# Weight-slab loads shared between the queues of SyncE and ScalarE in a local-attention and feed-forward kernel

## The edit

The issuing engine of the weight slabs is changed: by the parity of the step for the q/k, v and `w2` slabs and for the q/k slabs of stage 3, by a pattern of three for the v slabs of stage 3, and for `w1` every gate slab goes to ScalarE while the value slab stays on SyncE. The activations `xnT` of stage 3, which were shared already, swap queues. Buffers, sizes and the order of the computation are the same.

```diff
@@ phase2_A
-                S.dma("sp", slw[:, 0:c1 - c0],
+                S.dma("sp" if kc % 2 == 0 else "act", slw[:, 0:c1 - c0],
...
-            S.dma("sp", slv[:], dr["wqks"][l, kc * 128:(kc + 1) * 128, 1024:1536],
+            S.dma("sp" if kc % 2 == 0 else "act", slv[:], dr["wqks"][l, kc * 128:(kc + 1) * 128, 1024:1536],
@@ phase2_C
             S.dma("sp", sla[:].rearrange("p (kc f) -> p kc f", kc=8)[:, :, 0:wk],
                   src[:, :, k * 128:k * 128 + wk],
                   reads=[dbuf["w1s"]], writes=[slab])
-            S.dma("sp", slg[:].rearrange("p (kc f) -> p kc f", kc=8)[:, :, 0:wk],
+            S.dma("act", slg[:].rearrange("p (kc f) -> p kc f", kc=8)[:, :, 0:wk],
                   src[:, :, HID + k * 128:HID + k * 128 + wk],
                   reads=[dbuf["w1s"]], writes=[slgb])
...
-            S.dma("sp", sl2[0:wk, :], dr["w2s"][l, fk * 128:fk * 128 + wk, :],
+            S.dma("sp" if fk % 2 == 0 else "act", sl2[0:wk, :], dr["w2s"][l, fk * 128:fk * 128 + wk, :],
@@ stage 3
-            S.dma("sp" if kc % 2 else "act", xnT[kc][0][:],
+            S.dma(("sp", "act")[kc % 2], xnT[kc][0][:],
...
-                S.dma("sp", slw[:], dr["wqs"][kc * 128:(kc + 1) * 128,
+                S.dma("sp" if kc % 2 == 0 else "act", slw[:], dr["wqs"][kc * 128:(kc + 1) * 128,
...
-                S.dma("sp", slv[:], dr["wqs"][kc * 128:(kc + 1) * 128, 2048:3072],
+                S.dma(("act", "sp", "act")[kc % 3], slv[:], dr["wqs"][kc * 128:(kc + 1) * 128, 2048:3072],
```

## The program it belongs to

```python
x = L0_attn_x                                  # (8, 4096, 1024) float32
xn = _layernorm(x)
# banded attention without softmax on xn, then a layer norm
q, k, v = split(xn @ W_qkv + b_qkv, 3)         # W_qkv (1024, 3072)
s = _layer_norm(band(q k^T / scale) v)         # band of 256 tokens
# two layers of windowed attention and gated feed-forward on xn
for l in range(2):
    h = shift_token(y)
    q, k, v = split(h @ wqkv[l], 3)            # wqkv (1024, 1536), 8 heads of 64
    q, k = rotary_xpos(l2norm(q) * qs, l2norm(k) * ks)
    y = y + local_attention(q, k, v) @ wo[l]   # window 512, looks one window back
    h = layer_norm(shift_token(y))
    a, g = split(h @ w1[l] + b1[l], 2)         # w1 (1024, 5460)
    y = y + (a * gelu(g)) @ w2[l] + b2[l]      # w2 (2730, 1024)
out = x + s * silu(y)
```

## Baseline

| what | before |
|---|---|
| measured time, median of 2 runs | 8050.5 us (8007.05 to 8093.95) |
| profiled execution, its own time | 8023.2 us |
| its span on the slowest core | 8021.4 us |
| TensorE matmul busy | 4639.4 us (58%) |
| VectorE busy | 2096.7 us (26%) |
| ScalarE busy | 1642.8 us (20%) |
| GpSimd busy | 804.2 us (10%) |
| mean granted TensorE clock, cores 0 to 3 / 4 to 7 | 0.765 to 0.766 / 0.753 to 0.754 |
| matmuls of the first feed-forward product (L865 + L869) | 2255.1 us busy |
| matmuls of the second (L888) | 672.6 us busy, idle before them until the slab came 175.0 us |

### One profiled run, no edit

How to read it: one execution, slowest core, us unless ns; L and a number is a source line. 1 busy time by engine, 2 the same in 40 slices (tenths; PEclk the granted TensorE clock), 3 DMA queues, 4 the chain that set the end, 5 groups by cost and what they waited for, 6 DMA issues and landing times.

```text
span 8021.4 us, 66372 instructions; the slowest of 8 cores (7970.7 to 8021.4 us)
## 1 busy us (share of the span) xinstructions
PE 4639.4 (58%) x16148; PEld 1684.0 (21%) x16434; DVE 2096.7 (26%) x3347; ACT 1642.8 (20%) x3014; POOL 804.2 (10%) x747
## 2 busy tenths in 40 slices
PE   0015555555677777776555555576666767545544
PEld 0001111111122222222111111122222222222221
DVE  1123444334311111111343444511111110121122
ACT  0012222222211111111222222211111111223232
POOL 1011000110000000001100000000111000010111
PEclk9996666666678877887666666688888888767766
DMA  9951000000133333432000000033333443322322
GB/s 128 123 124 35 24 22 22 23 23 11 37 83 84 86 85 87 89 87 75 29 25 21 21 21 20 2 88 84 84 84 84 88 88 94 94 88 85 95 84 79
DMA packets 967439, 522.92 MB, mean 65 GB/s; under 512 B 759734, under 2 KB 882712, under 8 KB 964416
## 3 DMA queue, kind: packets, MB, share of 16 engines
q1 hardware_dynamic: 942720, 423.70, 21.8%
q0 software_dynamic: 5920, 57.20, 5.5%
q10 hardware_dynamic: 18432, 37.76, 1.5%
HBM read 541.56 MB, written 71.29 MB: 76 GB/s over the span
## 4 chain that ended last, share of the span: by engine, by line
PE 40%; DMA 15%; DVE 14%; ACT 9%; issue 9%; POOL 7%; another core or an unknown queue 4%; SPq 1%; ACTq 1%; DVEq 0%; POOLq 0%
PE ps_f L869 6%; DMA w2sl<-w2s 5%; DMA w1sl<-w1s 5%; PE ps_f L744 5%; PE ps_f L865 5%; DVE rl L751 5%; PE ps_f L888 5%; PE ps L1111 3%; PE ps_f L668 3%; ACT pT L733 3%; PE ps_f L719 2%; POOL tmp L844 2%; PE ps_f L693 2%; PE ps_f L782 2%
## 5 line engine op out<-in xcount | busy, mean ns | idle before, releaser
L865 PE MATMUL ps_f<-h2n,w1sl 128*128 128x512 bf16 (+1 forms) x2704 | 1102.1, 408 | 313.1 <-DVE h2n L847 276.6
L869 PE MATMUL ps_f<-h2n,w1sl 128*128 128x512 bf16 (+1 forms) x2816 | 1153.0, 409 | 149.1 <-DMA w1sl<-w1s 73.4
L888 PE MATMUL ps_f<-ffn,w2sl 128*128 128x512 bf16 (+1 forms) x2752 | 672.6, 391 | 186.7 <-DMA w2sl<-w2s 175.0
L733 ACT ACTIVATE pT<-ps_f,neg_m,rk_all 128x128 bf16<-128x128 f32 (+1 forms) x960 | 521.5, 616 | 982.8 <-DVE ps_f L727 939.7
L719 PE MATMUL ps_f<-qT,kT 64*128 64x128 bf16 (+1 forms) x960 | 336.4, 416 | 501.4 <-ACT pT L733 493.7
L877 DVE SCALAR_TENSOR_TENSOR ffn<-ps_f,b1a_col,gel 128x512 bf16<-128x512 f32 x352 | 264.2, 750 | 1222.5 <-ACT gel L873 1174.0
L873 ACT ACTIVATE gel<-ps_f,b1g_col 128x512 bf16<-128x512 f32 x352 | 241.8, 687 | 1190.9 <-PE ps_f L869 1190.7
L1111 PE MATMUL ps<-p3xnT,p3ws 128*128 128x512 bf16 x1007 | 311.8, 464 | 262.9 <-DMA p3ws<-wqs 144.5
L865 PEld LDWEIGHTS ps_f<-h2n,w1sl 128*128 128x128 bf16 (+1 forms) x2816 | 286.4, 102 | 837.1 <-issue 638.8
L841 POOL TENSOR_TENSOR tmp<-y,a_bc 128x512 f32<-128x512 bf16 x128 | 147.6, 1153 | 2976.5 <-ACT a_bc L832 2886.8
L751 DVE RECIPROCAL rl<-ps_f 1x512 f32<-1x512 f32 x128 | 429.0, 3352 | 2.9
(11 more groups left out here) (167 smaller groups left out, 4672.6 us busy)
## 6 DMA issues: line engine op xcount, KB each, us to landing
w1sl<-w1s SPq DMA_DIRECT2D x672, 256.0 KB, 3.8
w2sl<-w2s SPq DMA_DIRECT2D x336, 256.0 KB, 2.6
qksl<-wqks SPq DMA_DIRECT2D x512, 64.0 KB, 1.8
p3ws<-wqs SPq DMA_DIRECT2D x256, 128.0 KB, 2.1
p3vs<-wqs SPq DMA_DIRECT2D x128, 256.0 KB, 2.9
w1s<-w POOLq DMA_DIRECT2D x16, 1365.0 KB, 166.8
p1x<-x SPq DMA_DIRECT2D x32, 512.0 KB, 56.8
vsl<-wqks SPq DMA_DIRECT2D x128, 128.0 KB, 2.1
```

Of the source, the lines that this page charges most:

```text
L733: e.activation(out=pT[jt][0][:, a:b], in_=bank[:, 0:b - a], func=AF.Exp, bias=neg_m[0][:], scale=rk_all[0][:, jtg * 8 + h:jtg * 8 + h + 1]),
L865: S.op("pe", lambda e, kc=kc, wk=wk, sla=sla, pa=pa: e.matmul(out=pa[0:wk, :], lhsT=sla[:, kc * 128:kc * 128 + wk], rhs=h2n[kc][0][:], sta ...
L869: S.op("pe", lambda e, kc=kc, wk=wk, slg=slg, pg=pg: e.matmul(out=pg[0:wk, :], lhsT=slg[:, kc * 128:kc * 128 + wk], rhs=h2n[kc][0][:], sta ...
L888: S.op("pe", lambda e, fk=fk, c=c, wk=wk, sl2=sl2: e.matmul(out=ps_f[c][:], lhsT=sl2[0:wk, c * 128:(c + 1) * 128], rhs=ffn_sb[fk][0][0:wk, ...
```

## On the chip

The kernel now needs 26.7% more time.

| | before | after |
|---|---|---|
| measured time, median | 8023.05 us (10 runs, 7993.15 to 8133.56) | 10166.73 us (11 runs, 10153.98 to 10177.73) |
| ratio, 95% interval | 1 | 1.2672 [1.2631, 1.2713] |
| profiled execution, its own time / span | 8023.2 / 8021.4 us | 10165.18 / 10163.6 us |
| granted TensorE clock, by core | 0.753 to 0.766 | 0.692 to 0.701 |

The kernel became 27% slower.

A forecast was written before the change was run, and what follows sets the result against it. TensorE was expected to stand still each step for a gate slab requested behind ScalarE's gelu, then run slower. 8050 + 1760 + 150 = 9960 us, leaned to 9900 for a less affected clock, range 9300 to 10400.

The forecast's parts named there:

- main term: First feed-forward product: each step takes 9.6 us instead of 4.35, +5.2 us over 336 steps, +1760 us in all.
- The wait: First feed-forward product: TensorE stands still until 0.7 + 3.8 + 0.1 = 4.6 us after the end of the previous step.
- The step before: First feed-forward product before the change: 4.35 us per step, 3.4 us of matmuls, the rest mostly waiting for slabs.
- The clock: First feed-forward product: granted clock 0.6 to 0.7 makes the 15 matmuls after the wait about 5.0 us, not 3.3.
- The other loads: Odd slabs behind ScalarE's evictions: +2 us at some 32 attention boundaries, +3 us at 32 last-stage ones, about +150 us.
- The second product: Second feed-forward product: its odd slabs wait on ScalarE only for the last gelu, so taken as unchanged.
- The case for a faster kernel: First feed-forward product: two queues mostly remove 0.9 us waiting per step, about 7800 us; faster by over 2%: 3%.

## Review

### Why the prediction was right

The prediction was 9900 us with a range of 9300 to 10400; 10166.7 us was measured, 27% above the 8023 us before. Its reason holds, and its main term came out too small by 207 us: the wait was put somewhat too long and the slow matmuls behind it too short.

**The main cause.** The first feed-forward product runs in steps of 16 matmuls on two weight slabs, a value slab and a gate slab. The change moves the load of each step's gate slab from SyncE, which does nothing else, to ScalarE, whose list has it behind the gelu of the step before. That gelu waits for TensorE to end its step, and this wait stands in ScalarE's list ahead of the load. So the slab is asked for when it is already needed, and not a step ahead. With this one load moved alone the kernel took 10012.3 us, a ratio of 1.252. TensorE's wait for these slabs was then 1434.4 us, where it had been 105.1. With the load still issued by ScalarE, but listed one step earlier, it took as long as the kernel before, a ratio of 0.9999 [0.9965, 1.0034], though the loads landed no faster (4.1 us in the median). It is the place in an in-order list that costs, not the queue.

**The wait.** The prediction took 4.6 us from the end of a step to the restart of TensorE, 0.7 of them for the gelu. From the start of the gelu to the restart it was 4.26 us in the median, and TensorE's waits for these slabs rose from 105.1 to 1430.3 us, 4.26 us for each of 336 steps. So this term was about 0.3 us too large, and its make-up was partly wrong: the load doesn't wait for the 0.69 us of the gelu. It was issued 0.07 us after the gelu had started, because what stood in its way were the semaphore waits listed ahead of the gelu and not the gelu itself. The landing took 4.0 us in the median and not 3.8, and TensorE began about 0.2 us behind it.

**The step before.** The prediction split the 4.35 us of a step before into 3.4 us of matmuls and a rest that it called mostly waiting for slabs. That reading was wrong: the waits for `w1` slabs were 105.1 us in all, 0.3 us for each of 336 steps, and in the stretch that it read (2154 to 2246 us) TensorE waited 4.9 us of 92 for them, at a granted clock of 0.86. Such a mean is a share of 28% at half the clock, which by an estimate costs 13 us, so most of the rest was slow matmuls. The sum didn't suffer, since it used the whole step, and the mean step was 4.23 us.

**The clock.** The prediction expected TensorE to run slower after each standstill, at 0.6 to 0.7 of full speed, and the 15 matmuls behind the wait to take 5.0 us. They took about 5.8 us (2242.71 to the gelu at 2248.54). After 4.5 us without work the first 11 started about 0.43 us apart, the level of 1.2 GHz, and only the last four 0.22 us apart, that of 2.4 GHz. This term was mis-sized: a share of busy time read in slices of 200 us gives a mean clock, while here the slow stretch fell on the matmuls and the fast level came when most of them were over. The mean step measured 10.07 us, not 9.6, and grew by 5.84 us from 4.23, not by 5.25; 5.84 x 336 is 1962 us, where the feed-forward stages grew by 1967. The Trainium skill, TensorE: Matmul & The Clock Gate, section "HAM oscillation — how this bites in real kernels", describes this loop, a wait for data behind each tile and a start of the next at the lower clock. The trace agrees with it: a wait of about 4.2 us, and slow matmuls behind it in 331 of 336 steps.

That this is the clock and not something in the data is shown by a kernel with the gate loads moved alone and the standstill filled with 18 matmuls whose results nobody reads. The slab still came 4.1 us after its issue, but cores 0 and 1 took 646 and 652 us less than without the filling, and the clock of the first feed-forward stage rose from 0.71 to 0.91. It fits the sum: the feed-forward stages grew by 1967 us, 1325 of them (1430.3 less 105.1) more waiting for slabs, which leaves 642.

**The other loads.** Estimated at 150 us, they cost 175 by stages (97 in the attention, 78 in the last stage). With them alone moved the ratio was 1.036 [1.020, 1.051], and the two runs whose clock was nearest to that of the kernel before took 8209.7 and 8229.1 us, about 200 us above the kernel before. By parts the estimate was less exact: 64 us for the attention, where it was 97, and 96 for the last stage, where it was 78. In the attention the reason is the same on a smaller scale, read at one boundary in the timeline of the kernel after: ScalarE makes its last copy for one group of q/k columns, and behind the start of that copy asks for the odd slabs of the next group.

```profile
591.27 0.60 ACT L583 ACTIVATE shufq<-ps_f 128x512 bf16<-128x512 f32 x1 [0.73 <-PE ps_f L579]
591.35 5.25 ACTq L250 DMA_DIRECT2D qksl<-wqks  x4
...
593.47 5.70 PE L668 MATMUL ps_f<-y,qksl 128*128 128x512 bf16 x14 [1.97 <-DMA qksl<-wqks]
```

TensorE had done two matmuls of the group and waited 1.97 us; the prediction had put 2 us on such a boundary. In the last stage the waits for the v slabs grew from 42.0 to 122.1 us and those for the q/k slabs from 144.5 to 170.8; no timeline was read there, and that the cause is the same is not shown.

**The second product** was taken as unchanged, and it was: 175.0 us of waiting for `w2` slabs before and 182.3 after. Half of those loads also went to ScalarE, but in its list no other work stands between them.

**The sum.** 8023 + 1967 + 175 is 10165. The terms of the prediction gave 9960, and it then leaned 60 us lower for a less affected clock; the clock was more affected.

**The case for a faster kernel**, that two queues shorten issue and landing and win back 0.9 us of waiting per step, is refuted. Only 0.3 us per step were waiting, and listed early enough, with two queues at work, the loads landed after 3.9 and 4.1 us against 3.8 before, and the time didn't change. The Trainium skill, DMA: Bandwidth & Descriptors, section "Issuing engines are not separate DMA queues", says that such loads run on the same DMA engines and that only issuing time is saved; the ratio of 0.9999 agrees.

### What to carry to other kernels

Before a load is moved to a compute engine, look at what stands ahead of it in that engine's list and which events that waits for: the waits hold the load, not the work. A prefetch listed behind work that waits for the step in progress is no prefetch, however idle the engine is (ScalarE was 20% busy here); list it a step earlier. The second queue itself gave nothing here (a ratio of 0.9999). When TensorE gains a wait of several us in each short step, add the slow matmuls behind it to the cost: here they were a third of the loss.

### What the runs showed of the hardware that had not been expected

- A load on ScalarE's queue was issued 0.07 us after the start of the activation listed ahead of it, which took 0.69 us (so in 315 of 352 loads). The activation had only to start; the load came 0.05 us behind its own semaphore wait (2238.22 and 2238.27), which followed the three waits listed for the activation (2238.03 to 2238.14).
- After a standstill of 4.5 us TensorE worked 4.6 us at the lower clock (11 matmuls of 512 columns, 2242.71 to 2247.30) before the faster ones began, and it was so, with 6 to 14 slow matmuls, in 331 of 336 steps. Useless matmuls in the standstill, which raised TensorE's matmul count in the stage from 4386 to about 7400, made cores 0 and 1 650 us faster.
- A second queue changed the landing of a 256 KB slab by at most 0.3 us (3.8 before; 3.9 and 4.1 with both queues).
